# One wait of GpSimd taken out and VectorE's key sums moved three places down, in a one-core decoder layer

## Chip, cores and metric

The kernel runs on one core of one Trainium2 chip. The metric is the device time of one execution, in microseconds, as the median of several runs.

## What is computed

The reference is one decoder layer on x of 4 sequences x 512 tokens x 512 columns, float32 throughout. It has three residual steps, each on a layer norm of x: attention with 16 heads of 128, a feed-forward step that routes tokens by their id to one of 4 experts, and a mixture of 8 experts (top 2) beside a shared expert. The change lies in the attention step:

```
qkv = (x @ w_qkv).reshape(b, n, 3, H, DH).transpose(2, 0, 3, 1, 4)
sim = jnp.tanh(einsum('bhid,bhjd->bhij', q * SCALE, k) / SOFTCAP) * SOFTCAP
attn = softmax(where(causal_mask, mask_value, sim))
out = einsum('bhij,bhjd->bhid', attn, v) * gates
x = x + out.transpose(0, 2, 1, 3).reshape(b, n, H * DH) @ w_out
```

## The kernel before

Every float32 product is made of three matmuls on operands that are split in a high part (fp32r) and a low part, the rest: hi x hi, hi x lo, lo x hi (`triple`, L355 to L358). ScalarE (ACT) writes the high parts, VectorE (DVE) or GpSimd (POOL) subtracts to get the low ones.

The attention loop has 64 units u, one for each sequence (b = u // 16) and head (h = u % 16). Each engine has its own program with the same loop over u, in an order written by hand; they meet in semaphores. A unit u holds steps of three heads at once: the projection and scores of head u, the softmax and values of head u-1, and the output product of head u-2. The orders in one unit are:

- TensorE (PE): q projection; output part 0 of u-2; k projection; output part 1; where there is one, transposes of the next sequence's rows (`xnT_slot`, h = 8 to 11) or the gates' products (h = 12); a tile of v; output part 2; values of u-1; output part 3; scores of u. Output part i waits until the part before it was added to the residual (`output_in_turn` waits `y_added`), since all four use PSUM bank 7 in turn. Part 0 of the next head waits for `y_add(u-2, 3)` in the same way.
- ACT: tanh and exp of u-1; `q_hi`; in the slots of `pre_job`, `high_pre` (L774, a copy of 1528 columns); `k_hi`; high parts of v and of weights; `o_hi`.
- DVE: `q_lo`; `y_add` part 0; `p_part(u-1)`, which is the copy `p_hi` (L1189) and then the subtraction `p_lo` (L1190), each of 1280 columns; `k_lo`; `y_add` part 1; `sum_keys(u-1)` (L1213, four reductions that read `probs`); `xnT_low`; `v_low`; `y_add` part 2; `gate_add`; layer norm statistics in some units (`ln_stats`, `ln_eps`); `o_low`; `y_factors` (L1221 to L1229, which reads the sums); in some units `ln_apply` (L1032); `y_add` part 3.
- POOL: `mask(u-1)`, two multiplications of `probs` by the causal triangle (L634); then the wait on `p_lo_done`; then low parts of weights (`low`, L593): of w_out and w_qkv in units up to 16, and `low_pre` of 1528 columns in 34 slots, which are the units from 18 to 62 with u % 4 other than 1. These slots split the later stages' weights: the SP queue loads `pre_raw`, ACT makes the high part, POOL the low part, SP stores both and loads the next piece. Scatters of rows by token id (L639) follow in a few units.

The next tanh overwrites `probs` and waits for `keys_summed` and `p_lo_done` of the head before.

Of the kernel before, what the change touches and what calls it, by code (L numbers as in the profile page):

```python
# [65 lines left out]
def build(nc, x, token_ids, wqk_in, wv_in, wgates, wo_in, pre, out):  # L66
    with ExitStack() as ctx:
# [17 lines left out]
        def sem(name):  # L85
            return ctx.enter_context(nc.semaphore(name))
# [180 lines left out]
        S = {n: sem(n) for n in names.split()}  # L267
# [68 lines left out]
        def pre_job(u):  # L336

            return PRE_SLOTS.index(u) if u in PRE_SLOTS else None
# [7 lines left out]
        def gates_slot(u):  # L346
            b, h = divmod(u, HEADS)
            return b + 1 if b + 1 < BATCH and h == LN_IN + 3 + TB else None
# [231 lines left out]
        def _(pool):  # L580
# [6 lines left out]
            def rsqrt(n, lo=0, hi=TB):  # L587
                pool.wait_ge(S["ln_eps"], n + 1)
                nc.gpsimd.tensor_tensor(rstd[:, lo:hi], vareps[:, lo:hi], neghalf[:, lo:hi], ALU.pow).then_inc(S["ln_rstd"], 1)
# [5 lines left out]
            def low_qk(v, c):  # L595
                low(wqk_raw[:, c, :, :], wqk_hi[:, c, :, :], wqk_lo[:, c, :, :], "wqk_hi_done", 2 * v + c + 1, "wqk_split")

            def low_v(g, k):
                low(wv_raw[:, k, :], wv_hi[:, k, :], wv_lo[:, k, :], "wv_hi_done", KC * g + k + 1, "wv_split")

            def low_wo(w):
                low(wo_raw[:, :], wo_hi[:, w % 2, :], wo_lo[:, w % 2, :], "wo_hi_done", w + 1, "wo_split")

            def low_pre(j):
                low(pre_raw[:, :], pre_split[:, 0, :], pre_split[:, 1, :], "pre_hi", j + 1, "pre_lo")
# [24 lines left out]
            def mask(u):  # L630
                pool.wait_ge(S["exp_done"], u + 1)
                for diagonal in (probs[:, 0:2 * SEQ].rearrange("p (a c) -> p a c", a=2)[:, :, 0:P],
                                 probs[:, POFF[3]:POFF[3] + 2 * P].rearrange("p (a c) -> p a c", a=2)):
                    nc.gpsimd.tensor_tensor(diagonal, diagonal, causal[:, :, :], ALU.mult).then_inc(S["masked"], 1)  # L634

            def scatter_x(b, i):

                pool.wait_ge(S["xr_ready"], TB * b + i + 1)
                nc.gpsimd.indirect_dma_start(xs, bass.IndirectOffsetOnAxis(slot_x[:, TB * b + i:TB * b + i + 1], 0), xrows[:, i, :], None).then_inc(scat[i], 16)  # L639

            ln = len(FIRST_GROUPS)
            for u in range(U):
                b, h = divmod(u, HEADS)
                if u:
                    mask(u - 1)
                    pool.wait_ge(S["p_lo_done"], u)
                if 0 < u <= HEADS:
                    low_wo(u - 1)
                if u + 1 < HEADS:
                    low_qk(u + 1, 0)  # L650
                if u + 1 < HEADS:
                    low_qk(u + 1, 1)
                if u % TB == 0 and u // TB + 1 < GROUPS:
                    for k in range(KC):
                        low_v(u // TB + 1, k)
                if pre_job(u) is not None:
                    low_pre(pre_job(u))
                if b and LN_X + 3 <= h < LN_X + 5:
                    if b == 1 and h == LN_X + 3:
                        pool.wait_ge(S["zero_filled_x"], 16 * -(-XTILES // ZTILES))  # L660
                        pool.wait_ge(S["route_x_done"], 1)
                    for i in range(2 * (h - LN_X - 3), 2 * (h - LN_X - 3) + 2):
                        scatter_x(b - 1, i)
                if b and h == LN_X + 1 or b + 1 < BATCH and h == LN_IN + 1:
                    rsqrt(ln)
                    ln += 1
# [344 lines left out]
        def _(dve):  # L1011
# [162 lines left out]
            def lo_part(lo, ps, hi, hi_done, done, n):  # L1174
                dve.wait_ge(S[hi_done], n)
                nc.vector.tensor_tensor(lo, ps, hi.bitcast(F32), ALU.subtract).then_inc(S[done], 1)  # L1176

            def y_add(u, i, of=7):
                dve.wait_ge(S["y_ready"], TB * u + i + 1)
                dve.wait_ge(S["factor_done"], u + 1)  # L1180
                row = resid[:, TB * (u // HEADS) + i, :]
                nc.vector.scalar_tensor_tensor(out=row, in0=bank[of][:, :], scalar=factor[:, u % 2, i:i + 1], in1=row,  # L1182
                                               op0=ALU.mult, op1=ALU.add).then_inc(S["y_added"], 1)
# [23 lines left out]
            def sum_keys(u):  # L1207

                if u == 0:
                    dve.wait_ge(S["sums_zeroed"], 1)  # L1210
                for j in range(TB):
                    cols = probs[:, POFF[j]:POFF[j] + SEQ - P * j].rearrange("p (c k) -> p c k", k=BLOCK)
                    last = nc.vector.tensor_reduce(sums[:, j * P // BLOCK:, 0, j], cols, mybir.AxisListType.X, ALU.add, apply_transpose=True)  # L1213
                last.then_inc(S["keys_summed"], 1)
# [16 lines left out]
            def gate_add(b):  # L1231
                dve.wait_ge(S["gate_ready"], b + 1)
                of = gate_den[:, TB * b:TB * b + TB, :]
                turned = bank[4][:, :].rearrange("p (t h) -> p t h", t=TB)
                nc.vector.tensor_copy(of, turned[:, :, 0:HEADS]).then_inc(S["gate_sum"], 1)
                dve.wait_ge(S["gate_sum"], 2 * b + 1)
                nc.vector.tensor_tensor(of, turned[:, :, WG_LO:WG_LO + HEADS], of, ALU.add).then_inc(S["gate_sum"], 1)
# [39 lines left out]
            for u in range(U):  # L1277
                b, h = divmod(u, HEADS)
                lo_part(q_lo[:, :], bank[0][:, :], q_hi[:, :], "qk_hi_done", "q_lo_done", 2 * u + 1)
                if u >= 2:  # L1280
                    y_add(u - 2, 0)
                if u:
                    p_part(u - 1)
                if u == 0:
                    gate_add(0)
                    by_ids()
                    gate_plus(0)
                lo_part(k_lo[:, :], bank[1][:, :], k_hi[:, :], "qk_hi_done", "k_lo_done", 2 * u + 2)
                if u >= 2:
                    y_add(u - 2, 1)  # L1290
                if u:
                    sum_keys(u - 1)
                if xnT_slot(u) is not None:
                    xnT_low(xnT_slot(u), 2)
                if v_tile(u) is not None:
                    v_low(v_tile(u), 0)
                if u >= 2:
                    y_add(u - 2, 2, third_bank(u - 2))
                if gates_slot(u):
                    gate_add(gates_slot(u))  # L1300
                if b and LN_X <= h < LN_X + 2:
                    for i in range(2 * (h - LN_X), 2 * (h - LN_X) + 2):
                        ln_stats(ln, TB * (b - 1) + i)
                    if h == LN_X + 1:
                        ln_eps(ln)
                        ln += 1
                if b + 1 < BATCH and LN_IN <= h < LN_IN + 2:
                    if h == LN_IN:
                        dve.wait_ge(S["x_loaded"], 16 * (BATCH - 1))
                    for i in range(2 * (h - LN_IN), 2 * (h - LN_IN) + 2):  # L1310
                        ln_stats(ln, TB * (b + 1) + i)
                    if h == LN_IN + 1:
                        ln_eps(ln)
                        ln += 1
                if u:
                    o_low(u - 1)
                    y_factors(u - 1)
                route_x(u)
                if b and LN_X + 2 <= h < LN_X + 4:
                    for i in range(2 * (h - LN_X - 2), 2 * (h - LN_X - 2) + 2):  # L1320
                        if b > 1:
                            dve.wait_ge(scat[i], 16 * (b - 1))
                        ln_apply(ln - 1, TB * (b - 1) + i, xrows[:, i, :], "xr_ready")
                if b + 1 < BATCH and LN_IN + 2 <= h < LN_IN + 4:
                    for i in range(2 * (h - LN_IN - 2), 2 * (h - LN_IN - 2) + 2):
                        dve.wait_ge(S["xnT_ready"], TB * b + i + 1)
                        ln_apply(ln - 1, TB * (b + 1) + i, xn[:, i, :], "xn_ready")
                if u >= 2:
                    y_add(u - 2, 3)
                if gates_slot(u):  # L1330
                    gate_plus(gates_slot(u))
# [696 lines left out]
```

## Time and profile before

| | |
|---|---|
| median of 3 runs | 1618.6 us (1617.94 to 1619.91) |
| profiled execution, its own time | 1619.91 us |
| its span, first to last instruction | 1618.2 us |
| PE busy | 1578.9 us |
| DVE busy | 996.5 us |
| ACT busy | 585.7 us |
| POOL busy | 449.6 us |
| mean granted clock | 0.993 |

Busy times are those of the profiled execution. The times in the trace count from the start of the span, and the attention loop ends at about 1000 us. Matmuls overlap their weight loads (PEld), so a busy PE is one that has matmuls in flight all the time.

### The profile page before, as it was taken

To read this page: it belongs to the slowest core of one execution; us is meant where nothing else is said; L and a number is where in the kernel's file an instruction comes from. 1 tells how busy PE (TensorE), PEld (TensorE's weight loads), DVE (VectorE), ACT (ScalarE), POOL (GpSimd) and SP (SyncE) were. 2 spreads that over 40 slices of the span, in tenths; PEclk is the share of its full clock that TensorE was granted. 3 is DMA by queue.
4 is the path that set the end of the run, shared out by engine and by line. 5 is a ranking of instruction groups with operands and counts; after the bars stand their busy time and mean duration, and the time that the engine had idled before them with its cause. 6 is when DMAs were issued, how large, how long until landed. Compare 5 with 4: busy or idle time off the path is not lost.

```text
span 1618.2 us, 24283 instructions
## 1 busy us (share of the span) xinstructions
PE 1578.9 (98%) x8128; PEld 1362.5 (84%) x8129; DVE 996.5 (62%) x2189; ACT 585.7 (36%) x996; POOL 449.6 (28%) x378
## 2 busy tenths in 40 slices
PE   7989999999999999999999999999999999999996
PEld 6778788888888888888888887788999988999995
DVE  4788777788777787777787778434652482222221
ACT  4444443334444334344344344333211212333332
POOL 4434332133222233222233221202200003343331
PEclk9999999999999999999999999999999999999998
DMA  8775554686676686676686876653430016778742
GB/s 294 279 276 185 209 182 150 220 304 251 249 279 229 247 301 243 245 276 235 247 298 255 299 305 227 224 179 110 173 134 7 1 59 224 238 226 264 222 74 38
DMA packets 83345, 342.21 MB, mean 211 GB/s; under 512 B 8561, under 2 KB 8561, under 8 KB 77745
## 3 DMA queue, kind: packets, MB, share of 16 engines
q1 hardware_dynamic: 70224, 303.18, 51.2%
q0 software_dynamic: 13024, 37.79, 9.6%
q8 instruction: 55, 0.90, 0.2%
q14 instruction: 42, 0.34, 0.1%
HBM read 220.89 MB, written 120.05 MB: 211 GB/s over the span
## 4 chain that ended last, share of the span: by engine, by line
PE 87%; DVE 6%; DMA 3%; issue 1%; POOL 1%; ACT 1%; SPq 0%; POOLq 0%; ACTq 0%; DVEq 0%
PE bank L356 28%; PE bank L358 27%; PE bank L357 27%; PE bank L1829 1%; PE bank L1936 1%; DMA wqk<-wqk_parts 1%; DMA wqk_raw<-wqk_in 1%; DVE resid L1182 1%; DMA pre_raw<-pre 1%; DVE sums L1221 1%; DMA out<-x_early,ids_e 1%; POOL store L593 0%; PE bank L1797 0%; PE bank L1836 0%; PE bank L1623 0%
## 5 line engine op out<-in xcount | busy, mean ns | idle before, releaser
L634 POOL TENSOR_TENSOR probs<-probs,causal 128x256 f32<-128x256 f32 x126 | 90.7, 741 | 451.3 <-ACT probs L812 451.3
L356 PE MATMUL bank<-store,wqk 128*128 128x512 f32 x512 | 202.6, 396 | 0.4 <-DMA wqk<-wqk_parts 0.4
L358 PE MATMUL bank<-store,wqk 128*128 128x512 f32 x512 | 202.8, 396 | 0.0
L357 PE MATMUL bank<-store,wqk 128*128 128x512 f32 x512 | 202.6, 396 | 0.0
L1182 DVE SCALAR_TENSOR_TENSOR resid<-bank,factor,resid 128x512 f32<-128x512 f32 x256 | 189.2, 740 | 2.7 <-PE bank L358 2.5
L593 POOL TENSOR_TENSOR pre_split<-pre_raw,pre_split 128x1528 fp32r<-128x1528 f32 x34 | 120.9, 3555 | 98.9 <-DVE p_lo L1190 91.6
L810 ACT ACTIVATE probs<-bank 128x512 f32<-128x512 f32 x189 | 85.8, 528 | 130.6 <-PE bank L358 130.6
L1176 DVE TENSOR_TENSOR q_lo<-bank,q_hi 128x512 fp32r<-128x512 f32 x64 | 44.2, 691 | 116.3 <-ACT q_hi L857 116.2
L358 PEld LDWEIGHTS bank<-store,wqk 128*128 128x128 f32 x512 | 96.5, 188 | 23.0
L357 PEld LDWEIGHTS bank<-store,wqk 128*128 128x128 f32 x512 | 96.6, 189 | 21.0
L356 PEld LDWEIGHTS bank<-store,wqk 128*128 128x128 f32 x512 | 96.8, 189 | 20.7 <-DMA wqk<-wqk_parts 0.6
L356 PE MATMUL bank<-wo,o_hi 128*128 128x512 f32 x256 | 104.3, 408 | 9.8 <-DVE resid L1182 9.5
L1213 DVE TRANSPOSE_TENSOR_REDUCE sums<-probs 128x16 f32<-128x512 f32 (+3 forms) x256 | 107.6, 478 | 0.0
L356 PE MATMUL bank<-store 128*128 128x512 f32 x256 | 103.0, 402 | 1.9 <-POOL store L593 1.9
L356 PE MATMUL bank<-expert_w,xT_hi 128*128 x312 | 103.7, 332 | 0.4 <-DVE xT_lo L1356 0.4
L1386 DVE TENSOR_TENSOR aT_lo<-bank,aT_hi 96x128 fp32r<-96x128 f32 (+1 forms) x97 | 37.2, 417 | 105.4 <-ACT aT_hi L905 103.7
L358 PE MATMUL bank<-wo,o_lo 128*128 128x512 f32 x256 | 101.5, 396 | 0.0
L357 PE MATMUL bank<-wo,o_hi 128*128 128x512 f32 x256 | 100.7, 393 | 0.0
L358 PE MATMUL bank<-store 128*128 128x512 f32 x256 | 100.6, 393 | 0.0
L357 PE MATMUL bank<-expert_w,xT_hi 128*128 x312 | 100.5, 322 | 0.0
L358 PE MATMUL bank<-expert_w,xT_lo 128*128 x312 | 100.4, 322 | 0.0
L357 PE MATMUL bank<-store 128*128 128x512 f32 x256 | 100.3, 392 | 0.0
(329 smaller groups left out, 3918.8 us busy)
## 6 DMA issues: line engine op xcount, KB each, us to landing
pre_parts<-pre_split SPq DMA_DIRECT2D x34, 1528.0 KB, 6.4
wqk<-wqk_parts SPq DMA_DIRECT2D x96, 512.0 KB, 3.3
pre_raw<-pre SPq DMA_DIRECT2D x34, 764.0 KB, 7.7
store<-wv_parts SPq DMA_DIRECT2D x12, 2048.0 KB, 9.2
wo<-wo_parts SPq DMA_DIRECT2D x48, 512.0 KB, 6.7
expert_w<-pre_parts SPq DMA_DIRECT2D x8, 2816.0 KB, 11.4
wqk_parts<-wqk SPq DMA_DIRECT2D x16, 1024.0 KB, 5.0
expert_w<-pre_parts SPq DMA_DIRECT2D x8, 1536.0 KB
```

The source lines that it names most:

```text
L356: nc.tensor.matmul(out_ap, a_hi, b_hi, start=first, stop=False)
L357: nc.tensor.matmul(out_ap, a_hi, b_lo, start=False, stop=False)
L358: return nc.tensor.matmul(out_ap, a_lo, b_hi, start=False, stop=last)
L593: nc.gpsimd.tensor_tensor(lo, raw, hi.bitcast(F32), ALU.subtract).then_inc(S[done], 1)
L634: nc.gpsimd.tensor_tensor(diagonal, diagonal, causal[:, :, :], ALU.mult).then_inc(S["masked"], 1)
L810: nc.scalar.activation(probs[:, lo:lo + n], bank[2 + i][:, 0:n], ACT.Tanh, scale=SCALE / SOFTCAP).then_inc(S["tanh_done"], 1)
L1176: nc.vector.tensor_tensor(lo, ps, hi.bitcast(F32), ALU.subtract).then_inc(S[done], 1)
L1182: nc.vector.scalar_tensor_tensor(out=row, in0=bank[of][:, :], scalar=factor[:, u % 2, i:i + 1], in1=row, op0=ALU.mult, op1=ALU.add).then_i ...
L1213: last = nc.vector.tensor_reduce(sums[:, j * P // BLOCK:, 0, j], cols, mybir.AxisListType.X, ALU.add, apply_transpose=True)
L1221: last = nc.vector.tensor_copy(sums[0:BLOCK, :, a, :], sums[a * BLOCK:a * BLOCK + BLOCK, :, 0, :])
L1386: nc.vector.tensor_tensor(aT_lo[0:w, c0:c1, :], aT_bank(ph, c0, c1, w), aT_hi[0:w, c0:c1, :].bitcast(F32), ALU.subtract).then_inc(S[f"{ph} ...
L1829: last = nc.tensor.transpose(bank[AT + c // KC][0:w, c % KC * P:c % KC * P + P], act_sb[:, c0:c0 + w], ident[:, :])
```

## The change

Two edits. POOL no longer waits for `p_lo_done` after the mask, so what follows the mask in its program starts when its own inputs are there. On DVE, `sum_keys(u-1)` moves from behind `y_add` part 1 to behind `xnT_low`, `v_low`, `y_add` part 2 and `gate_add`.

```diff
@@ POOL, the loop over u
                 if u:
                     mask(u - 1)
-                    pool.wait_ge(S["p_lo_done"], u)
                 if 0 < u <= HEADS:
                     low_wo(u - 1)
@@ DVE, the loop over u
                 if u >= 2:
                     y_add(u - 2, 1)
-                if u:
-                    sum_keys(u - 1)
                 if xnT_slot(u) is not None:
                     xnT_low(xnT_slot(u), 2)
                 if v_tile(u) is not None:
...
                 if gates_slot(u):
                     gate_add(gates_slot(u))
+                if u:
+                    sum_keys(u - 1)
```

## Rows read from the trace of the kernel before

**Rows 1.** The page: span, and busy us of each engine.

```profile
span 1618.2 us, 24283 instructions
...
PE 1578.9 (98%) x8128; PEld 1362.5 (84%) x8129; DVE 996.5 (62%) x2189; ACT 585.7 (36%) x996; POOL 449.6 (28%) x378
```

**Rows 2.** Stretches: busy PE, PEld, DVE, ACT, POOL, granted clock, DMA share, GB/s.

```profile
100.00:103.90 3.90, 0.00 (x0) 0.00 (x0) 3.59 (x11) 0.30 (x1) 1.20 (x2) 1.00 1.08 444
104.20:107.60 3.40, 3.40 (x9) 2.67 (x9) 2.44 (x4) 0.00 (x0) 0.00 (x0) 0.50 0.97 400
```

**Rows 3.** Waits to 1010 us: who waited for whom, total us, times, longest.

```profile
PE bank L356 <- DVE resid L1182: 9.5, 6, 4.3
...
POOL pre_split L593 <- DVE p_lo L1190: 91.6, 32, 3.5
POOL wo L593 <- ACT wo L768: 69.6, 15, 9.3
```

**Rows 4.** Timeline, DVE in unit 38: start, us taken, engine, line, tiles.

```profile
613.72 0.81 DVE L1189 CAST p_hi<-probs 128x1280 fp32r<-128x1280 f32 x1
614.56 1.49 DVE L1190 TENSOR_TENSOR p_lo<-probs,p_hi 128x1280 fp32r<-128x1280 f32 x1
615.97 0.68 DVE L1176 TENSOR_TENSOR k_lo<-bank,k_hi 128x512 fp32r<-128x512 f32 x1
616.57 0.74 DVE L1182 SCALAR_TENSOR_TENSOR resid<-bank,factor,resid 128x512 f32<-128x512 f32 x1
617.23 1.69 DVE L1213 TRANSPOSE_TENSOR_REDUCE sums<-probs 128x16 f32<-128x512 f32 x4
```

**Rows 5.** Timeline, ACT, POOL and PE in unit 38.

```profile
612.31 1.47 ACT L774 ACTIVATE pre_split<-pre_raw 128x1528 fp32r<-128x1528 f32 x1
...
616.13 3.55 POOL L593 TENSOR_TENSOR pre_split<-pre_raw,pre_split 128x1528 fp32r<-128x1528 f32 x1 [2.83 <-DVE p_lo L1190]
...
618.55 0.39 PE L356 MATMUL bank<-wo,o_hi 128*128 128x512 f32 x1
```

**Rows 6.** DVE beside POOL: timeline at 12.4 and 100 us, durations of one line (min/median/max).

```profile
12.36 1.48 POOL L593 TENSOR_TENSOR store<-wv_raw,store 128x512 fp32r<-128x512 f32 x1
...
12.62 1.51 DVE L1032 TENSOR_SCALAR rows<-resid,meanvar,rstd 128x512 f32<-128x512 f32 x1
...
L1032 DVE TENSOR_SCALAR rows<-resid,meanvar,rstd x16: 532/541/1510, 6.3 to 656.5; 128x512 f32<-128x512 f32 x16
...
99.97 0.63 DVE L1129 TENSOR_TENSOR by_id_above<-by_id_ahead,past_first 128x64 f32<-128x64 f32 x1
...
101.57 0.23 DVE L1129 TENSOR_TENSOR by_id_above<-by_id_ahead,past_second 128x64 f32<-128x64 f32 x1
...
L1221 DVE COPY sums<-sums x192: 182/183/1253, 49.6 to 1006.1; 32x64 f32<-32x64 f32 x192
```

**Rows 7.** Timeline, ACT in unit 31.

```profile
508.59 1.48 ACT L774 ACTIVATE pre_split<-pre_raw 128x1528 fp32r<-128x1528 f32 x1 [0.61 <-DMA pre_raw<-pre]
```

**Rows 8.** Timeline, DVE and PE in unit 42 and at the next unit's part 0.

```profile
675.52 0.82 DVE L1189 CAST p_hi<-probs 128x1280 fp32r<-128x1280 f32 x1
...
684.16 0.69 DVE L1176 TENSOR_TENSOR o_lo<-bank,o_hi 128x512 fp32r<-128x512 f32 x1 [1.18 <-ACT o_hi L828]
...
686.72 0.73 DVE L1182 SCALAR_TENSOR_TENSOR resid<-bank,factor,resid 128x512 f32<-128x512 f32 x1
...
680.79 0.39 PE L356 MATMUL bank<-wo,o_hi 128*128 128x512 f32 x1
...
688.77 0.39 PE L356 MATMUL bank<-wo,o_hi 128*128 128x512 f32 x1
```

**Rows 9.** Timeline, DVE's `o_low` and last addition in unit 21, then PE.

```profile
364.47 0.69 DVE L1176 TENSOR_TENSOR o_lo<-bank,o_hi 128x512 fp32r<-128x512 f32 x1
...
367.93 0.74 DVE L1182 SCALAR_TENSOR_TENSOR resid<-bank,factor,resid 128x512 f32<-128x512 f32 x1
...
368.91 0.40 PE L356 MATMUL bank<-wo,o_hi 128*128 128x512 f32 x1
```

## The prediction, made before the changed kernel was run

> **What bounds the kernel now.** I read the page first. The span is 1618.2 us and PE has matmuls in flight for 1578.9 of them [rows 1], so time is only won where PE waits and lost wherever a new wait reaches PE. The view of waits says where that is in the attention loop: PE waited six times for an addition to the residual on DVE (L1182), 9.5 us in all; POOL stood 91.6 us in front of `pre_split`, put down to `p_lo`, while its weight pieces of units up to 16 waited for ACT instead [rows 3]. So the removed wait matters in the slots of `low_pre` (34, units 18 to 62) and hardly elsewhere. The timelines of single units then give the distances: for every DVE result, when is it done and when does PE ask for it. The reader should look at those, and at what DVE and POOL do when they are in SBUF together.
>
> **The removed wait: when does POOL start?** In unit 38 DVE copies `p_hi` from 613.72 to 614.53 and subtracts `p_lo` from 614.56 to 616.05 [rows 4]. ACT's half of the slot ends at 612.31 + 1.47 = 613.78, and POOL, idle for 2.83 us before 616.13, was done with its mask at 613.30 [rows 5]. Without the wait POOL's 3.55 us subtraction is issued at about 613.9 (an estimate: 0.1 to 0.15 us after ACT's end). That is behind the copy's start and well before `p_lo`'s.
>
> **What the two do to each other.** In this kernel the wait keeps every `p_hi` and `p_lo` apart from POOL, so no row shows that pair. The nearest rows do. At 12.4 us POOL's subtraction was issued while a DVE `tensor_scalar` was at work and took 1.48 us; the next `tensor_scalar`, issued at 12.62, behind POOL, took 1.51 us, against a median of 0.541 [rows 6]. It ended at 14.13, 0.29 us after POOL's at 13.84, so 0.25 us of its own 0.541 lay before that end. A DVE subtraction with both inputs in SBUF took 0.63 us beside POOL's mask and 0.23 after it; a `sums` copy took up to 1.253 us against 0.182 [rows 6]. So they take turns: who is issued first runs, and the other waits until about 0.2 us before its end. The order of the new slot is the one at 12.4 us: DVE, POOL, DVE.
>
> The Trainium skill, SBUF — State Buffer, section "Who interferes with whom", says the same of this pair and goes further: whichever engine issues first keeps the shared ports for its whole instruction. The rows agree on the order; they show the second one finishing about 0.2 us sooner than a hold to the very end would allow. By the page's form each slot would cost 0.2 us more than below, 34 x 0.2 = 6.8 us, an estimate, and the time would be about 1702 us.
>
> **What a slot then costs.** POOL runs from the copy's end, 614.53, to 618.08; `p_lo` ends at 618.08 - 0.2 + 1.49 = 619.4 instead of 616.05, 3.3 us later. `k_lo` and `y_add` part 1 are queued behind it on DVE. Part 1 ended at 616.57 + 0.74 = 617.31 [rows 4] and would end at 620.6. PE's output part 2 needs it, and was issued at 618.55 [rows 5]: the cover is 1.24 us, so PE stands 3.3 - 1.24 = 2.1 us. Nothing later in the unit asks earlier: the values want `p_lo` (619.4) only after part 2, the scores want `k_lo` still later. In the six slots with transposes (24, 26, 27, 40, 42, 43) part 2 comes at 680.79 - 675.52 = 5.27 us after the copy's start, not 618.55 - 613.72 = 4.83 [rows 4, 5, 8], so 1.7 us. In the two slots with the gates' products (28, 44) PE has more work ahead of part 2 and I count nothing. Bounds for a slot: 0 if `p_lo` gets in first, 2.3 if the whole 3.55 us counts.
>
> **How many slots?** In 12 (u % 4 = 2) the piece was loaded a unit earlier, and ACT's part follows `q_hi` at once, as in unit 38. In the others ACT may wait for the load, as in unit 31, where it stood 0.61 us for it and started at 508.59 [rows 7]. But POOL would now end 616.13 - 614.53 = 1.6 us sooner, so the next load starts sooner, while PE, and with it the next unit's `q_hi`, comes 2.1 us later. That is 3.7 us of room, more than unit 31's wait; I count all 34. Bound: 12. Sum: 26 x 2.1 + 6 x 1.7 = 54.6 + 10.2 = 65 us. If only 12 are caught: 12 x 2.1 = 25 us.
>
> **What POOL's earlier end brings:** nothing that PE waits for. Its next mask waits for ACT's exp; the pieces are needed after the attention.
>
> **The moved sums.** They take 1.69 us [rows 4]. Where they stood, part of them filled a wait for `v_hi` that now stays idle. Behind `y_add` part 2 they fill the wait for `o_hi`, 1.18 us in unit 42 [rows 8]. So `o_low`, the factors and `y_add` part 3 come 1.69 - 1.18 = 0.5 us later in a plain unit; there part 3 ends at 686.72 + 0.73 = 687.45 and PE asks at 688.77 [rows 8], so 1.3 us cover it: nothing. `keys_summed` is later too, but the next tanh waits for the scores, which end after `o_hi`. In the caught slots DVE reaches part 2 later, PE has shifted with it, and the sums still end near `o_hi`.
> It costs where layer norm statistics stand between: there DVE has no idle time before `o_low` (unit 21: part 3 ends at 367.93 + 0.74 = 368.67, PE asks at 368.91 [rows 9]). Shift 1.7 less 0.24 gives 1.45 us. There are two such units without a slot after unit 16 (21, 37), 2.9 us; five with a slot or its neighbours (19, 22, 35, 38, 51), where a wider gap and PE's shift leave about 0.6 each, 3 us; and units 2 to 7, where PE already waits for this very addition [rows 3]: four plain ones at 0.5 or less and two with statistics (5, 6) at 1.0 to 1.7, together about 4 us. Sum 10 us; bounds 0 (the shift hidden) and 12 x 1.7 = 20 (every unit with statistics pays fully). For `v_low` and part 2 themselves the move brings nothing: both already waited for ACT and PE.
>
> **The sum.** The profiled execution took 1619.9 us, 1.7 over its span [rows 1] and 1.3 over the median of 1618.6. 1619.9 + 65 + 10 = 1695 us, 4.7% over the median.
>
> **Rivals.**
> - *`p_lo` gets in first.* The link from the copy to `p_lo` is 0.03 us short, and POOL waits it out. Then only the moved sums count: 1620 + 10 = 1630. Against it: at 12.4 us POOL went between two DVE instructions that stood as close.
> - *Only the 12 slots whose piece is there* meet `p_lo`: 1620 + 25 + 10 = 1655. For it: ACT's wait in unit 31; against it, the 3.7 us of room.
> - *The clock falls too.* PE stood still from 100.0 to 103.9 and ran at a granted clock of 0.50, the lower of its two levels, from 104.2 to 107.6 [rows 2]. If each of 34 gaps of 2.1 us did that, some 3.4 us at half speed would cost 1.7 us more each: 1695 + 58 = 1753. Against it: PE's other waits, 9.5 - 4.3 = 5.2 us over five [rows 3], are of about 1 us each and PE is still busy 98% of the span [rows 1].
> - *Faster.* POOL and `p_lo` run side by side, POOL frees the pieces up to 2.4 us sooner, ACT waits less for the next one, and the earlier `v_low` keeps DVE ahead where PE waits for additions. The most that is to be had are the 9.5 us of those waits [rows 3]: 1620 - 9 = 1611. It decides if `p_lo` keeps 1.49 us beside POOL; the 0.63 us for 0.23 speak against that. The same without any gain, and with the shift hidden, is no change, 1619.
>
> **How the numbers follow.** All slots caught 0.68; 12 slots 0.10; `p_lo` first 0.10; clock too 0.05; no change 0.03; faster 0.04. The measurement tells about 0.2% from no change. All but the last two are slower: 0.93. Around the likeliest, the sizes of a slot (1.6 to 2.4) and of the sums (0 to 20) give 1668 to 1722. Reaching to the case of 12 slots gives 1650 to 1722 and leaves out under 2 in 10.
>
> **What would show it.** In the changed kernel `p_lo` (L1190) should take about 5 us instead of 1.49 in some 34 of 63 cases, at an unchanged `p_hi`; PE should wait for L1182 about 65 us more, in pieces near 2 us, before output part 2; POOL's wait for `p_lo` should be gone; unit 21 should show a PE wait of over a microsecond before part 0. Wrong if `p_lo` stays at 1.49 us beside POOL, if DVE's copy is the one held up and something other than part 1 comes late, or if the granted clock falls below 0.95 in the loop.

## The result and the profile after

| | before | after |
|---|---|---|
| median of 4 runs | 1618.8 us (1617.9 to 1619.9) | 1698.8 us (1694.4 to 1700.1) |
| ratio | | 1.049, 95% interval 1.047 to 1.051 |
| span of the profiled execution | 1618.2 us | 1697.5 us |
| mean granted clock | 0.993 | 0.988 |

The change costs 80 us. In the kernel after, VectorE's lines are one lower than before: `p_hi` is L1188, `p_lo` L1189, `y_add` L1181. The page:

```profile
span 1697.5 us, 24220 instructions
...
PE 1598.1 (94%) x8128; PEld 1365.9 (80%) x8129; DVE 1102.3 (65%) x2189; ACT 583.9 (34%) x996; POOL 473.0 (28%) x378
```

DVE looks 106 us busier with the same 2189 instructions, and POOL 23 us. That is the first thing to see: here a busy time that grows while the work does not is time in which instructions are held up, as the lines below show. Against [rows 1], PE's share fell from 98% to 94%. The waits of the attention loop, in the columns of [rows 3]:

```profile
PE bank L356 <- DVE resid L1181: 66.4, 44, 4.5
...
PE bank L356 <- DVE p_lo L1189: 4.3, 2, 2.7
...
POOL pre_split L593 <- ACT pre_split L773: 19.4, 34, 1.3
```

PE's waits for the residual grew from 9.5 us in 6 to 66.4 us in 44, and in front of `pre_split` POOL waits only for ACT. Where DVE's time went, by line (min/median/max in ns):

```profile
L1188 DVE CAST p_hi<-probs x63: 814/817/3416, 43.5 to 1066.7; 128x1280 fp32r<-128x1280 f32 x63
...
L1189 DVE TENSOR_TENSOR p_lo<-probs,p_hi x63: 1491/4698/4723, 44.3 to 1067.6; 128x1280 fp32r<-128x1280 f32 x63
```

The median `p_lo` is 4.70 us, three times the 1.49 of [rows 4]. The longest copy, 3.42 us, is one of two that POOL held up instead. A plain slot, unit 32, on DVE, POOL and PE, which answers to [rows 4, 5]:

```profile
552.09 0.81 DVE L1188 CAST p_hi<-probs 128x1280 fp32r<-128x1280 f32 x1
552.94 4.71 DVE L1189 TENSOR_TENSOR p_lo<-probs,p_hi 128x1280 fp32r<-128x1280 f32 x1
557.57 0.68 DVE L1175 TENSOR_TENSOR k_lo<-bank,k_hi 128x512 fp32r<-128x512 f32 x1
558.17 0.73 DVE L1181 SCALAR_TENSOR_TENSOR resid<-bank,factor,resid 128x512 f32<-128x512 f32 x1
...
552.24 4.06 POOL L593 TENSOR_TENSOR pre_split<-pre_raw,pre_split 128x1528 fp32r<-128x1528 f32 x1 [0.56 <-ACT pre_split L773]
...
558.96 0.50 PE L356 MATMUL bank<-wo,o_hi 128*128 128x512 f32 x1 [1.86 <-DVE resid L1181]
...
561.63 0.44 PE L356 MATMUL bank<-wo,o_hi 128*128 128x512 f32 x1
```

POOL's subtraction is issued 0.15 us after the copy's start, is held for about half a microsecond (4.06 us instead of 3.55), and ends at 556.30. `p_lo` ends at 557.65, 1.35 us after it. Output part 2 (558.96) starts when part 1 is added; 561.63 is part 3.

Two slots, units 22 and 38, went the other way round: DVE came late out of the units before, POOL was issued first, and it was the copy that waited (unit 38):

```profile
652.77 3.39 DVE L1188 CAST p_hi<-probs 128x1280 fp32r<-128x1280 f32 x1
656.19 1.49 DVE L1189 TENSOR_TENSOR p_lo<-probs,p_hi 128x1280 fp32r<-128x1280 f32 x1
...
651.94 3.53 POOL L593 TENSOR_TENSOR pre_split<-pre_raw,pre_split 128x1528 fp32r<-128x1528 f32 x1 [0.28 <-ACT pre_split L773]
```

Both units follow one with statistics, where the moved sums made part 3 late and PE had already stood 1.4 us before part 0. Part 1 is added 6.2 us after the copy's start (6.8 in the other slots), and PE asks for it later than in a plain unit, so it stands only 0.9 us before part 2.

The slots with transposes (unit 42, which answers to [rows 8]) wait less, and unit 21 has the wait before part 0 ([rows 9]):

```profile
718.68 0.82 DVE L1188 CAST p_hi<-probs 128x1280 fp32r<-128x1280 f32 x1
...
725.54 0.50 PE L356 MATMUL bank<-wo,o_hi 128*128 128x512 f32 x1 [1.43 <-DVE resid L1181]
...
381.47 0.74 DVE L1181 SCALAR_TENSOR_TENSOR resid<-bank,factor,resid 128x512 f32<-128x512 f32 x1
...
382.26 0.50 PE L356 MATMUL bank<-wo,o_hi 128*128 128x512 f32 x1 [1.22 <-DVE resid L1181]
```

And the granted clock, in stretches (columns as in [rows 2]): beside the two that the kernel before has, near 104 and 170 us, it is at its lower level in five places of the loop, and for 6.8 us instead of 3.4 near 104 us. Two of the five (the others begin at 591.9, 793.3 and 926.4 us):

```profile
523.60:526.90 3.30, 3.30 (x10) 2.83 (x9) 2.40 (x6) 0.00 (x0) 0.00 (x0) 0.50 0.99 320
...
994.70:998.00 3.30, 3.30 (x13) 3.11 (x12) 2.22 (x5) 0.19 (x1) 0.00 (x0) 0.50 1.00 322
```

The 79.3 us of span, worked out from these views: PE's waits for the residual 66.4 - 9.5 = 57; its waits for `p_lo` 4.3 - 0.7 = 3.6 (2.7 in the last slot, unit 62, where no product covers the values, and 1.6 in unit 1, where it was 0.7 before); 38 more stops, each of which costs 0.16 us beyond the idle time shown, because the last matmul before it is still draining (a gap of 2.02 us between issues shows as 1.86 idle), 6; six stretches of 3.4 us at half speed, 10. Together 77, and 2 to 3 us are not accounted for.

### The profile page after: what moved, and what is told of

It is laid out like the page before. It is cut to its first block, busy times and chain, and to the rows that moved or that the text cites. A ratio compares the mean times of both kernels' runs of the same rounds, so it can differ in the third digit from the quotient of the medians.

```text
span 1697.5 us, 24220 instructions
## 1 busy us (share of the span) xinstructions
PE 1598.1 (94%) x8128; PEld 1365.9 (80%) x8129; DVE 1102.3 (65%) x2189; ACT 583.9 (34%) x996; POOL 473.0 (28%) x378
## 4 chain that ended last, share of the span: by engine, by line
PE 70%; DVE 16%; issue 9%; ACT 2%; DMA 1%; POOL 1%; POOLq 0%; SPq 0%; DVEq 0%; ACTq 0%
PE bank L356 23%; PE bank L358 22%; PE bank L357 22%; DVE resid L1181 3%; DVE p_lo L1189 3%; DVE p_hi L1188 2%; DVE sums L1212 1%; PE bank L1828 1%; PE bank L1935 1%; ACT q_hi L856 1%; DVE stats L1020 1%; DVE k_lo L1175 1%; DVE sums L1220 1%; DMA out<-x_early,ids_e 1%; DVE denom L1226 1%
## 5 line engine op out<-in xcount | busy, mean ns | idle before, releaser
L1181 DVE SCALAR_TENSOR_TENSOR resid<-bank,factor,resid 128x512 f32<-128x512 f32 x256 | 189.0, 741 | 16.9 <-PE bank L358 16.8
L1189 DVE TENSOR_TENSOR p_lo<-probs,p_hi 128x1280 fp32r<-128x1280 f32 x63 | 197.8, 3140 | 2.1
L356 PE MATMUL bank<-wo,o_hi 128*128 128x512 f32 x256 | 109.6, 428 | 66.5 <-DVE resid L1181 66.4
L593 POOL TENSOR_TENSOR pre_split<-pre_raw,pre_split 128x1528 fp32r<-128x1528 f32 x34 | 137.1, 4033 | 19.4 <-ACT pre_split L773 19.4
L356 PEld LDWEIGHTS bank<-wo,o_hi 128*128 128x128 f32 x256 | 48.7, 190 | 93.8 <-DVE resid L1181 87.0
L356 PE MATMUL bank<-expert_w,xT_hi 128*128 x312 | 103.8, 333 | 0.6 <-DVE xT_lo L1355 0.6
L356 PE MATMUL bank<-store 128*128 128x512 f32 x256 | 102.7, 401 | 1.5 <-POOL store L593 1.5
L827 ACT ACTIVATE o_hi<-bank 128x512 fp32r<-128x512 f32 x64 | 38.3, 598 | 189.3 <-PE bank L358 189.3
L357 PE MATMUL bank<-wo,o_hi 128*128 128x512 f32 x256 | 101.5, 396 | 0.0
L358 PE MATMUL bank<-store 128*128 128x512 f32 x256 | 100.5, 393 | 0.0
```

The source lines that it names most:

```text
L356: nc.tensor.matmul(out_ap, a_hi, b_hi, start=first, stop=False)
L357: nc.tensor.matmul(out_ap, a_hi, b_lo, start=False, stop=False)
L358: return nc.tensor.matmul(out_ap, a_lo, b_hi, start=False, stop=last)
L593: nc.gpsimd.tensor_tensor(lo, raw, hi.bitcast(F32), ALU.subtract).then_inc(S[done], 1)
L827: nc.scalar.activation(o_hi[:, u % 2, :], bank[5][:, :], ACT.Copy).then_inc(S["o_hi_done"], 1)
L1189: nc.vector.tensor_tensor(p_lo[:, :], probs[:, :], p_hi[:, :].bitcast(F32), ALU.subtract).then_inc(S["p_lo_done"], 1)
```

## The experiments

Ratios are against the kernel before, with their 95% intervals.

**The wait alone.**

```diff
                     mask(u - 1)
-                    pool.wait_ge(S["p_lo_done"], u)
```

> The kernel before with POOL's wait taken out and nothing else. If the two engines take turns in the order of issue (my reading), p_lo takes about 4.7 us in 32 to 34 slots, PE stands about 2.0 us before output part 2 in the plain slots and 1.6 in those with transposes, and the granted clock falls a few times; the time is 1619 + 55 (these waits) + 3 (the last slot) + about 8 (clock) = 1685 us. If the loss came from the moved sums, this is 1619. If the two parts need each other, it lies below 1670.

Measured: 1707.9 us, ratio 1.055 (1.053 to 1.057). More than both edits together, and 23 us above what I expected. The slots are as expected (`p_lo` 4.71 us, PE's gap before part 2 2.02 us plain and 1.58 with transposes), but a second wait joins them. Unit 32 of this kernel on DVE, and PE's part 3:

```profile
551.64 0.82 DVE L1188 CAST p_hi<-probs 128x1280 fp32r<-128x1280 f32 x1
...
557.72 0.73 DVE L1181 SCALAR_TENSOR_TENSOR resid<-bank,factor,resid 128x512 f32<-128x512 f32 x1
558.38 1.68 DVE L1212 TRANSPOSE_TENSOR_REDUCE sums<-probs 128x16 f32<-128x512 f32 x4
559.98 0.65 DVE L1171 TENSOR_TENSOR store<-bank,store 128x512 fp32r<-128x512 f32 x1
560.56 0.72 DVE L1181 SCALAR_TENSOR_TENSOR resid<-bank,factor,resid 128x512 f32<-128x512 f32 x1
...
561.34 0.50 PE L356 MATMUL bank<-wo,o_hi 128*128 128x512 f32 x1
```

With the sums in their old place, `v_low` and part 2 queue behind them once `p_lo` has made DVE late, and output part 3 starts 9.70 us after the copy (561.34 - 551.64). In the kernel after it started at 561.63 - 552.09 = 9.54. In the slots with transposes PE stands another 0.65 us before part 3. A plain slot unit lasts 17.30 us here, 17.06 after and 14.92 before; one with transposes 17.9, 17.03 and 15.35. In a loop where `p_lo` is late, moving the sums is a gain. There were also seven more stretches of 3.4 us at the lower clock than before, about 12 us, against six in the kernel after.

**The moved sums alone.**

```diff
                     y_add(u - 2, 1)
-                if u:
-                    sum_keys(u - 1)
...
                     gate_add(gates_slot(u))
+                if u:
+                    sum_keys(u - 1)
```

> The kernel before with the sums moved and the wait kept. My reading: o_low and the factors come 0.5 us later in plain units, which costs nothing, and up to 1.7 us later in units with statistics; 1619 + 10 = 1629 us, with PE's waits before output part 0 up by 8 to 12 us and p_lo at 1.49 us. If the move is free, 1619; if it is the cause of the loss, 1690.

Measured: 1635.6 us, ratio 1.010 (1.008 to 1.012): 15.5 us, not 10. PE's waits for the residual:

```profile
PE bank L356 <- DVE resid L1182: 20.8, 17, 4.5
```

That is 11.3 us and 11 stops more than [rows 3]; `p_lo` stays at 1.49. Plain units from 14 on still last 14.9 us: their spare time holds. The cost is in units with statistics. Unit 5 on DVE shows the shape:

```profile
115.88 1.68 DVE L1213 TRANSPOSE_TENSOR_REDUCE sums<-probs 128x16 f32<-128x512 f32 x4
117.48 1.38 DVE L1021 BATCH_NORM_STATS2 stats<-resid 128x6 f32<-128x512 f32 x2
118.89 0.69 DVE L1176 TENSOR_TENSOR o_lo<-bank,o_hi 128x512 fp32r<-128x512 f32 x1
...
122.25 0.52 DVE L1143 TENSOR_SCALAR class_of<-class_of 128x19 f32<-128x19 f32 x1
122.80 0.65 DVE L1144 TENSOR_TENSOR by_id_tile_f<-by_id_tile_f,class_of 128x19 f32<-128x19 f32 x1
...
124.02 0.74 DVE L1182 SCALAR_TENSOR_TENSOR resid<-bank,factor,resid 128x512 f32<-128x512 f32 x1
...
122.00 1.40 POOL L634 TENSOR_TENSOR probs<-probs,causal 128x256 f32<-128x256 f32 x2 [6.42 <-ACT probs L812]
...
124.82 0.50 PE L356 MATMUL bank<-wo,o_hi 128*128 128x512 f32 x1 [2.89 <-DVE resid L1182]
```

Nothing on DVE waits between the sums and part 3, so all of the shift arrives there. PE stood 3.05 us for it where it stood 0.69 before. That is more than the 1.7 us of the sums: the later chain also runs into POOL's next mask (122.00 to 123.40). Beside it a scaling (L1143) took 0.52 us and an addition with both inputs in SBUF (L1144) 0.65, where each took 0.19 in the kernel before, 0.8 us more together. In the other units with statistics PE stood about 0.5 us (after units 18, 34, 50), 1.0 (6, 19, 22, 35, 38, 51) and 1.4 (21, 37).

**POOL's piece in two halves** (the kernel after, with this).

```diff
-                    sp.wait_ge(S["pre_lo"], j + 1)
+                    sp.wait_ge(S["pre_lo"], 2 * j + 2)
...
-                low(pre_raw[:, :], pre_split[:, 0, :], pre_split[:, 1, :], "pre_hi", j + 1, "pre_lo")
+                half = PRE_JOB // 2
+                for at in (0, half):
+                    of = slice(at, at + half)
+                    low(pre_raw[:, of], pre_split[:, 0, of], pre_split[:, 1, of], "pre_hi", j + 1, "pre_lo")
```

> The changed kernel with POOL's 1528 columns of a slot done as two instructions of 764. Taking turns: DVE's p_lo gets in between the two, so it takes one half (about 1.8 us) plus 1.2 = 3.0 us instead of 4.7; it is 1.5 us late against a cover of 1.24, so PE stands 0.2 to 0.3 us in a slot: 1619 + 10 (sums) + 8 = 1637 us. If instead both engines only run at a lower rate while they overlap, cutting the piece changes nothing: p_lo 4.7 us and 1699 us.

Measured: 1640.6 us, ratio 1.013 (1.012 to 1.015). 58 of the 80 us are back with the same work in the same overlap. Of unit 30 and then of unit 19, each DVE and POOL:

```profile
505.77 3.03 DVE L1192 TENSOR_TENSOR p_lo<-probs,p_hi 128x1280 fp32r<-128x1280 f32 x1
...
505.06 5.46 POOL L593 TENSOR_TENSOR pre_split<-pre_raw,pre_split 128x764 fp32r<-128x764 f32 x2 [0.56 <-ACT pre_split L776]
...
333.39 1.49 DVE L1192 TENSOR_TENSOR p_lo<-probs,p_hi 128x1280 fp32r<-128x1280 f32 x1
...
334.04 4.39 POOL L593 TENSOR_TENSOR pre_split<-pre_raw,pre_split 128x764 fp32r<-128x764 f32 x2 [1.92 <-ACT pre_split L776]
```

In unit 30 DVE gets in between the halves: 3.03 us, one half less. In unit 19 ACT's part came 0.7 us after `p_lo` had been issued, and now POOL is the one that waits (4.39 us for two halves of about 1.8) while `p_lo` takes its 1.49. A lower rate for both while they overlap would have kept 4.7 us and 1699. Nine slots escape in this way (19, 24, 27, 32, 35, 40, 48, 55, 56), because ACT waits for the load of the piece again, as in [rows 7]: 14 times, against 22 in the kernel before and none in the kernel after. Here PE loses 0.3 us or less in most caught slots, and POOL ends 5.6 us after the copy's start instead of 4.2. Which of the two brings the late loads back, this run does not separate.

**ACT's high_pre behind k_hi** (the kernel after, with this).

```diff
-                if pre_job(u) is not None:
-                    high_pre(pre_job(u))
                 act.wait_ge(S["k_ready"], u + 1)
                 nc.scalar.activation(k_hi[:, :], bank[1][:, :], ACT.Copy).then_inc(S["qk_hi_done"], 1)
+                if pre_job(u) is not None:
+                    high_pre(pre_job(u))
```

> The changed kernel, without POOL's wait, but ACT's high_pre goes behind k_hi. POOL's piece is then ready about 3.7 us after the p_hi copy starts, behind p_lo's end at 2.3. Taking turns in the order of issue: p_lo is back at 1.49 us with no wait on it anywhere, and only the sums cost: 1629 us. If an absent wait lets POOL in by another way, or POOL's later end hurts the next load, it is over 1640.

Measured: 1635.1 us, ratio 1.009 (1.008 to 1.011), the time of the moved sums alone. That is 6 us above my 1629, which had the sums at 10 us; the mechanism is as expected. `p_lo` in all 63 cases:

```profile
L1189 DVE TENSOR_TENSOR p_lo<-probs,p_hi x63: 1491/1492/2455, 44.8 to 1004.6; 128x1280 fp32r<-128x1280 f32 x63
```

No wait is back; POOL's input simply comes behind `p_lo`. The one long case, 2.46 us, is in unit 1, where POOL's piece of w_out is ready early and goes between copy and subtraction in the same way; PE waited 1.6 us for it.

**POOL only writes** (the kernel after, with this; the low parts of the later stages' weights are zero).

```diff
-                low(pre_raw[:, :], pre_split[:, 0, :], pre_split[:, 1, :], "pre_hi", j + 1, "pre_lo")
+                pool.wait_ge(S["pre_hi"], j + 1)
+                nc.gpsimd.memset(plain(pre_split[:, 1, :]), 0.0).then_inc(S["pre_lo"], 1)
```

> The changed kernel, but POOL's subtraction in a slot is replaced by a memset of the same 1528 columns of the low part: POOL writes and reads nothing (so the low parts of the later stages' weights are zero). What counts is how long p_lo takes in the slots. If p_lo is held up by any POOL work in SBUF, it takes the memset (about 1.6 us) plus 1.2 = 2.8 us. If it is held up only by POOL's reads, it stays at 1.49 us, and the time is that of the moved sums alone, 1635 us.

Measured: 1634.2 us, a single run. Units 18 and 20, DVE and POOL:

```profile
317.91 0.82 DVE L1189 CAST p_hi<-probs 128x1280 fp32r<-128x1280 f32 x1
318.76 1.49 DVE L1190 TENSOR_TENSOR p_lo<-probs,p_hi 128x1280 fp32r<-128x1280 f32 x1
...
318.04 2.00 POOL L606 MEMSET pre_split<- 128x1528 f32 x1 [0.55 <-ACT pre_split L774]
...
348.90 1.62 DVE L1189 CAST p_hi<-probs 128x1280 fp32r<-128x1280 f32 x1
...
348.47 1.37 POOL L606 MEMSET pre_split<- 128x1528 f32 x1 [0.56 <-ACT pre_split L774]
```

The memset, 1.37 us on its own, is held by the copy (2.00 us) and then runs beside `p_lo` to 320.04 with no effect on it. Issued first, in unit 20, it holds up the copy (1.62 for 0.82). So the subtraction with two inputs in SBUF collides with POOL's reads, the copy with its writes too. ACT waited for no load in this run, though PE lost nothing in the slots: a POOL that is done early is enough for that.

**Part 3 ahead of the factors** (the kernel before, with this).

```diff
                 if u:
                     o_low(u - 1)
+                if u >= 2:
+                    y_add(u - 2, 3)
+                if u:
                     y_factors(u - 1)
...
-                if u >= 2:
-                    y_add(u - 2, 3)
```

> The kernel before, with y_add part 3 put ahead of y_factors, behind o_low. If the waits of PE before output part 0 come from the factors and whatever follows them in front of that addition, they go (9.8 us) and with them two stretches at the lower clock (3.4 us); the pile of work in units 4 and 8 still holds up q_lo somewhat, about 3 us: 1620 - 10 = 1610 us. If the addition waits for output part 3 there and only shifts the delay to o_low, no change, 1620.

Measured: 1610.7 us, ratio 0.995 (0.994 to 0.996), 0.5% faster than the kernel before. PE's waits for the residual:

```profile
PE bank L356 <- DVE resid L1182: 2.0, 2, 1.6
```

No stretch of the loop was at the lower clock any more; the mean is 0.998.

**The same, without POOL's wait, high_pre behind k_hi.** The edits are those shown above.

> As the one with the earlier part 3, and also POOL's wait taken out with ACT's high_pre behind k_hi, the sums where they were. If the absent wait is harmless once the piece is ready behind p_lo, this has p_lo at 1.49 us everywhere, loses the late k_hi of unit 39 (1.1 us), and takes 1609 us. If high_pre behind k_hi delays v_hi or the next piece's load, it is above the other by several us.

Measured: 1612.9 us, ratio 0.997 (0.995 to 0.998). I expected 1609 and a gain over the earlier part 3 alone, 0.995 (0.994 to 0.996); there is none, and the intervals overlap. In unit 39 nothing was left to gain: PE stood 0.9 us before part 2 there in the kernel before, and no more once part 3 comes early. And the absent wait is not harmless: `p_lo` is at 1.49 us in all slots, but took 2.46 in unit 1 and again in unit 5. Unit 5, DVE, POOL and PE:

```profile
103.08 1.74 DVE L1188 CAST p_hi<-probs 128x1280 fp32r<-128x1280 f32 x1
104.85 2.46 DVE L1189 TENSOR_TENSOR p_lo<-probs,p_hi 128x1280 fp32r<-128x1280 f32 x1
...
102.84 1.29 POOL L593 TENSOR_TENSOR wo<-wo_raw,wo 128x512 fp32r<-128x512 f32 x1 [3.21 <-ACT wo L767]
104.08 4.35 POOL L593 TENSOR_TENSOR wqk<-wqk_raw,wqk 128x512 fp32r<-128x512 f32 x2
...
108.63 0.50 PE L356 MATMUL bank<-wo,o_hi 128*128 128x512 f32 x1 [1.71 <-DVE resid L1181]
```

POOL's pieces of w_out and w_qkv, which moving `high_pre` does not touch, hold up first the copy and then the subtraction. PE's waits for the residual and for `p_lo` are 3.3 and 1.6 us here, against 2.0 and 0.7 with the wait: 2.2 us, the difference of the two medians.

**The sums moved, part 3 ahead of the factors, the wait kept.**

> The kernel with the sums moved and the wait kept, and part 3 ahead of the factors. If the 15 us of the moved sums all go through part 3 being late, they are gone: within 2 us of the kernel with the earlier part 3 alone, about 1611 us. If they go through o_low or the factors themselves, 1620 or more.

The edits are again those shown above. Measured: 1613.7 us, ratio 0.996 (0.995 to 0.997). PE's waits for the residual are 2.3 us in 4. Of the 15.5 us that the moved sums cost, 3.0 are left against the earlier part 3 alone, where I expected at most 2; the two intervals overlap, so that is hardly told from nothing. The cost went through part 3 standing at the end of DVE's unit.

## Why the prediction was right, and where two of its terms were not

The time, 1698.8 against 1695, and the main mechanism hold. By its steps:

- *POOL starts behind the copy and ahead of `p_lo`.* So in 32 of 34 slots, 0.15 us after the copy's start. In units 22 and 38 POOL came first, which I had named only as a way to be wrong; PE stood 0.9 us before part 2 there, not 2.
- *They take turns, whoever is issued first runs.* Shown three ways: by cutting the piece, by delaying its input, and by slots that turned round when ACT was late. One row was misnamed: the instruction of 0.63 and 0.23 us in [rows 6] is a comparison, not a subtraction, with both inputs in SBUF all the same. The Trainium skill, SBUF — State Buffer, section "Who interferes with whom", has the rest: a DVE instruction with two inputs in SBUF contends with a GpSimd instruction that reads SBUF, not with one that only writes. The trace agrees: `p_lo` took 1.49 us beside the memset and 4.71 beside the subtraction. `p_lo` was done 1.35 us after POOL, so 0.14 us of its 1.49 lay before POOL's end: it is held a little less than to the very end, as in [rows 6], from which I had taken 0.2.
- *3.3 us later, cover 1.24, 2.1 us a slot.* Measured 3.2 later. PE stood 1.9 to 2.0 us in 18 of the 26 plain slots, but 1.5 in five that follow a late part 3 (20, 23, 36, 39, 52), where PE was late itself, and 0.9 in the two that turned round; 1.58 for my 1.7 with transposes, 0.2 with the gates for my nothing. In unit 62 the wait is not before part 2 but before the values, 2.8 us. Together 58 us, not 65.
- *Hardly elsewhere.* Nearly: in unit 1 POOL's piece of w_out now meets `p_lo` (2.46 us), and PE waits 1.6 us for it where it waited 0.7.
- *All 34 slots.* Right: ACT waited for no load. Of the two reasons given, POOL's earlier end and PE's loss, the memset run shows that the first can do it without the second.
- *10 us for the sums.* In the kernel after PE's gaps before part 0 grew by 9 us. Alone the move cost 15.5, and there the term was mis-sized: 1.0 instead of 0.6 us in five units, 0.5 instead of nothing in three, 2.4 instead of at most 1.7 in unit 5, where the shifted chain met the mask, and 1.7 for another 3.4 us at the lower clock. Units 21 and 37 cost 1.4, as said. The upper bound of 20 held.
- *The two terms simply add.* This failed. I wrote that in the caught slots the sums still end near `o_hi`, which is so, but did not price what they do in their old place when `p_lo` is late: they hold up `v_low` and part 2. The wait alone costs 88 us, the sums alone 15.5, both 80. The moved sums took 9 us off the other edit's loss.
- *The clock.* I put its fall at nothing in the sum and made it a rival at every stop. It was between: of the 18 gaps of about 2 us five were followed by a stretch at 0.50, and one fall lasted longer; about 10 us. The ground that I gave against a fall was misread. The five other waits of the kernel before were not of about 1 us each: four were of 0.4 to 0.7 us, and one, after unit 8, was of 2.9, and the clock stood at 0.50 behind it:

```profile
169.61 0.80 PE L356 MATMUL bank<-wo,o_hi 128*128 128x512 f32 x1 [2.94 <-DVE resid L1182]
...
169.60:172.40 2.80, 2.79 (x7) 2.22 (x8) 1.65 (x3) 0.00 (x0) 0.00 (x0) 0.50 0.69 290
```

The slots were the large term, and the sound one. That they came out 7 us under the forecast and the clock 10 us over it offset one another, so the closeness of the total is partly luck.

## What to carry over

A wait that looks like mere caution may be what keeps two engines from meeting: before taking one out, look which instructions never overlap in the trace, and price the pair from the nearest ones that do. Price an edit in the state that the other edits create: moving the sums cost 15 us in one loop and saved 9 in another. And look at the last item of an engine's unit: an addition that had been ready for microseconds stood behind work that nobody waited for, and putting it first gained 8 us where both edits lost.

## What the runs showed that I had not expected

- A copy on DVE is held up by a POOL instruction that only writes (1.62 us for 0.82), the two-input subtraction is not (1.49 us).
- PE gaps of about 2 us mostly left the granted clock at 1.00, and in 5 of 18 cases were followed by 3.4 us at 0.50. Which ones, the runs do not settle.
- A kernel without waits before part 0 (1610.7 us) also had no stretch at the lower clock in the loop: the two that went, 3.4 us each at half speed, are worth about 3 of its 8 us.
- Taking POOL's wait out cost something even with the piece of the slots out of the way: the weight pieces of units 1 and 5 met `p_hi` and `p_lo`, and PE waited 1.6 us in unit 1 (0.7 with the wait) and 1.7 in unit 5 (none).
